# Splitting every product of a two-pass graph kernel into two row halves of the TensorE array

### What is the reference?

```python
x_spec = jnp.einsum('nk,nc->kc', A, x)                  # A^T x
coefs  = jnp.exp(-evals * jnp.clip(t[0], 1e-08, None))[:, None]
y      = jnp.einsum('nk,kc->nc', A, coefs * x_spec)     # A (coefs * A^T x)
r      = x + y
out    = (r - mean(r)) / sqrt(var(r) + 1e-5)            # over the 128 columns
```

### Which lines change?

Each matmul of 128 contraction rows becomes two of 64 rows. The upper half of the partitions goes to one PSUM bank and the lower half to another, so a block holds two banks instead of one. At the block's end ScalarE copies the first bank to `sums` as before, and VectorE adds the second bank to it; only then is the block's sum ready for the transposes. The order and the number of columns of the products stay the same, the number of matmuls and of weight loads doubles.

```diff
--- before.py
+++ after.py
@@ -20,6 +20,8 @@
 UNITS = 2 * PHASE
 RAW = 6
 SPLIT = 3
+HALVES = 2
+ROWS = P // HALVES
 XQ = T * C
 WARM = 40
 EPS = 1e-5
@@ -58,7 +60,7 @@
         std = sb("std", [P, T])
         rstd = sb("rstd", [P, T])
 
-        ps_acc = pb("ps_acc", [P, 2, W])
+        ps_acc = pb("ps_acc", [P, 2, HALVES, W])
         ps_turn = pb("ps_turn", [P, T, C])
         ps_warm = pb("ps_warm", [P, P])
 
@@ -78,6 +80,7 @@
         lo_ready = sem("lo_ready")
         hi_used = sem("hi_used")
         lo_used = sem("lo_used")
+        first_half_ready = sem("first_half_ready")
         sums_ready = sem("sums_ready")
         turned = sem("turned")
         y_hi_ready = sem("y_hi_ready")
@@ -150,7 +153,7 @@
                 act.wait_ge(lo_used, (b + 1) * PER_BLOCK)
                 if b >= 2:
                     act.wait_ge(turned, b - 1)
-                nc.scalar.activation(sums[:, b % 2], ps_acc[:, b % 2], ACT.Copy).then_inc(sums_ready, 1)
+                nc.scalar.activation(sums[:, b % 2], ps_acc[:, b % 2, 0], ACT.Copy).then_inc(first_half_ready, 1)
 
             def round_y(b):
 
@@ -217,6 +220,12 @@
                 nc.vector.tensor_tensor(a_lo[:, u % SPLIT], raw[:, u % RAW], a_hi[:, u % SPLIT].bitcast(F32),
                                         ALU.subtract).then_inc(lo_ready, 1)
 
+            def add_half(b):
+
+                dve.wait_ge(first_half_ready, b + 1)
+                nc.vector.tensor_tensor(sums[:, b % 2], sums[:, b % 2], ps_acc[:, b % 2, 1], ALU.add)\
+                    .then_inc(sums_ready, 1)
+
             def low_y(b):
 
                 dve.wait_ge(y_hi_ready, b + 1)
@@ -274,6 +283,8 @@
                         .then_inc(neg_t_ready, 1)
                 done = u - SPLIT + 1
                 b = done // PER_BLOCK - 1
+                if done >= PER_BLOCK and done % PER_BLOCK == 0:
+                    add_half(b)
                 if done % PER_BLOCK == 1 and b >= 0:
                     if b < BLOCKS:
                         low_y(b)
@@ -282,6 +293,7 @@
                 if done % PER_BLOCK == 2 and b >= BLOCKS:
                     norm_rows(b - BLOCKS)
                 low_unit(u)
+            add_half(2 * BLOCKS - 1)
             add_rows(BLOCKS - 1)
             norm_rows(BLOCKS - 1)
 
@@ -298,9 +310,18 @@
                     last = nc.tensor.transpose(ps_turn[:, m], sums[:, b % 2, m * P:(m + 1) * P], ident[:])
                 last.then_inc(turned, 1)
 
+            def product(u, i, side, part, opens, closes):
+
+                b, k = u // PER_BLOCK, u % PER_BLOCK * T + i
+                for h in range(HALVES):
+                    span = slice(h * ROWS, (h + 1) * ROWS)
+                    mm = nc.tensor.matmul(ps_acc[:, b % 2, h], side[span, k * C:(k + 1) * C],
+                                          part[span, u % SPLIT, i * W:(i + 1) * W],
+                                          start=opens and k == 0, stop=closes and k == N // P - 1)
+                return mm
+
             def unit(u):
                 b, q = u // PER_BLOCK, u % PER_BLOCK
-                acc = ps_acc[:, b % 2]
                 s_hi, s_lo = (x_hi, x_lo) if u < PHASE else (y_hi, y_lo)
                 if q == 0 and b >= 2:
                     pe.wait_ge(sums_ready, b - 1)
@@ -311,21 +332,16 @@
                 if b == BLOCKS:
                     pe.wait_ge(y_lo_ready, q + 1)
                 for i in range(T):
-                    k = q * T + i
-                    tile, cols = slice(k * C, (k + 1) * C), slice(i * W, (i + 1) * W)
                     if u == 0:
                         pe.wait_ge(hi_ready, i + 1)
-                    nc.tensor.matmul(acc, s_hi[:, tile], a_hi[:, u % SPLIT, cols], start=k == 0, stop=False)
+                    product(u, i, s_hi, a_hi, True, False)
                     if b == 0 and i == 0:
                         pe.wait_ge(x_lo_ready, q + 1)
-                    mm = nc.tensor.matmul(acc, s_lo[:, tile], a_hi[:, u % SPLIT, cols], start=False, stop=False)
+                    mm = product(u, i, s_lo, a_hi, False, False)
                 mm.then_inc(hi_used, 1)
                 pe.wait_ge(lo_ready, made(u))
                 for i in range(T):
-                    k = q * T + i
-                    tile, cols = slice(k * C, (k + 1) * C), slice(i * W, (i + 1) * W)
-                    mm = nc.tensor.matmul(acc, s_hi[:, tile], a_lo[:, u % SPLIT, cols], start=False,
-                                          stop=k == N // P - 1)
+                    mm = product(u, i, s_hi, a_lo, False, True)
                 mm.then_inc(lo_used, 1)
 
             pe.wait_ge(identity_ready, 1)
```

### What did one profiled run look like?

The page is one execution under the profiler, slowest core; times in us unless marked ns, Lnnn a source line. Parts: engine busy times, 40 slices in busy tenths (PEclk is TensorE's granted clock), DMA queues, the critical chain, the costliest instruction groups (busy, mean ns, idle before and its releaser), DMA issues.

```text
span 379.5 us, 4291 instructions
## 1 busy us (share of the span) xinstructions
PE 366.2 (96%) x1640; PEld 301.3 (79%) x1640; DVE 325.3 (86%) x285; ACT 267.2 (70%) x198; POOL 0.7 (0%) x6
## 2 busy tenths in 40 slices
PE   8599999999999999999999999999999999999992
PEld 7376888888888888888888888888888888888881
DVE  2499998979879797987979799898999989899883
ACT  4677977868687786868768687586767758766730
POOL 0000000000000000000000000000000000000000
PEclk9899999999999999999999999999999999999998
DMA  7999999999999999999999999989999998999700
GB/s 219 386 417 423 419 422 419 423 419 395 384 400 355 427 339 400 355 363 403 334 427 352 405 347 357 427 304 421 391 395 417 337 420 345 427 390 379 320 29 28
DMA packets 21476, 138.71 MB, mean 365 GB/s; under 512 B 2640, under 2 KB 2640, under 8 KB 5200
## 3 DMA queue, kind: packets, MB, share of 16 engines
q1 hardware_dynamic: 21456, 138.44, 91.8%
HBM read 136.33 MB, written 2.10 MB: 365 GB/s over the span
## 4 chain that ended last, share of the span: by engine, by line
PE 88%; DMA 7%; DVE 2%; ACT 1%; SPq 1%; issue 0%; DVEq 0%
PE ps_acc L327 29%; PE ps_acc L321 29%; PE ps_acc L318 29%; DMA raw<-in_a_cols 7%; PE ps_turn L298 2%; DVE a_lo L217 1%; ACT a_hi L146 1%; SPq L114 0%; DVE rows L257 0%; SPq L106 0%; DVE stat L243 0%; DVE rows L236 0%; ACT sums L153 0%; DVE mean_var L249 0%; ACT std L171 0%
## 5 line engine op out<-in xcount | busy, mean ns | idle before, releaser
L217 DVE TENSOR_TENSOR a_lo<-raw,a_hi 128x2048 fp32r<-128x2048 f32 x127 | 285.8, 2287 | 37.5 <-ACT a_hi L146 36.8
L146 ACT ACTIVATE a_hi<-raw 128x2048 fp32r<-128x2048 f32 x127 | 239.8, 1917 | 48.2 <-PE ps_acc L321 37.8
L318 PE MATMUL ps_acc<-a_hi,x_hi 128*128 128x512 f32 x256 | 101.8, 398 | 4.4 <-ACT a_hi L146 3.5
L321 PE MATMUL ps_acc<-a_hi,x_lo 128*128 128x512 f32 x256 | 100.7, 393 | 0.0
L318 PE MATMUL ps_acc<-a_hi,y_hi 128*128 128x512 f32 x256 | 100.5, 393 | 0.0
L321 PE MATMUL ps_acc<-a_hi,y_lo 128*128 128x512 f32 x256 | 99.9, 390 | 0.0
L327 PE MATMUL ps_acc<-a_lo,x_hi 128*128 128x512 f32 x256 | 69.2, 392 | 0.5 <-DVE a_lo L217 0.2
L327 PE MATMUL ps_acc<-a_lo,y_hi 128*128 128x512 f32 x256 | 68.5, 390 | 0.0
L318 PEld LDWEIGHTS ps_acc<-a_hi,x_hi 128*128 128x128 f32 x256 | 48.6, 190 | 15.5 <-issue 4.1
L327 PEld LDWEIGHTS ps_acc<-a_lo,x_hi 128*128 128x128 f32 x256 | 47.8, 188 | 12.4 <-DVE a_lo L217 2.2
L321 PEld LDWEIGHTS ps_acc<-a_hi,x_lo 128*128 128x128 f32 x256 | 48.7, 190 | 9.7
(11 more groups left out here) (20 smaller groups left out, 47.3 us busy)
## 6 DMA issues: line engine op xcount, KB each, us to landing
raw<-in_a_rows SPq DMA_DIRECT2D x64, 1024.0 KB, 8.3
raw<-in_a_cols SPq DMA_DIRECT2D x63, 1024.0 KB, 8.7
x_raw<-in_x SPq DMA_DIRECT2D x8, 256.0 KB, 10.8
out<-rows SPq DMA_DIRECT2D x8, 256.0 KB, 7.8
raw<-in_a_cols SPq DMA_DIRECT2D x4, 256.0 KB, 5.2
coef<-in_evals SPq DMA_DIRECT2D x1, 16.0 KB, 10.2
t_col<-in_t SPq DMA_DIRECT2D x1, 0.5 KB, 9.2
```

Source lines behind the costliest of these rows:

```text
L146: nc.scalar.activation(a_hi[:, u % SPLIT], raw[:, u % RAW], ACT.Copy).then_inc(hi_ready, 1)
L217: nc.vector.tensor_tensor(a_lo[:, u % SPLIT], raw[:, u % RAW], a_hi[:, u % SPLIT].bitcast(F32), ALU.subtract).then_inc(lo_ready, 1)
L318: nc.tensor.matmul(acc, s_hi[:, tile], a_hi[:, u % SPLIT, cols], start=k == 0, stop=False)
L321: mm = nc.tensor.matmul(acc, s_lo[:, tile], a_hi[:, u % SPLIT, cols], start=False, stop=False)
```

### How long did it take before?

| what | value |
|---|---|
| the profiled execution's own time | 381.32 us |
| its span | 379.5 us |
| TensorE matmul busy | 366.2 us (96%), 1640 instructions |
| TensorE weight load busy | 301.3 us (79%) |
| VectorE busy | 325.3 us (86%) |
| ScalarE busy | 267.2 us (70%) |
| mean granted TensorE clock | 0.993 |
| read from HBM | 136.33 MB, 365 GB/s over the span |

### What was predicted before the run?

The prediction took TensorE to set the time, with the products' pace unchanged. It summed 381.4 us, 0.75 for the last addition and 3.5 for row changes to 385.7, so 386 us, range 369 to 425.

### Faster or slower?

The edit cost 2.1% of the run time.

The changed kernel takes 389.08 us (388.58 to 390.27), the kernel before 381.25 us beside it: a ratio of 1.0213 (95% interval 1.0188 to 1.0238), 7.8 us slower.

The account below looks back on a forecast made before the run.

Parts of the forecast that it names:

- The halves run at the same time and a pair keeps the pace of one matmul: TensorE's products: two 64-row matmuls overlap at 227 ns a pair; the opposite, one after the other, 730 us, got 15%.
- The rival: TensorE's products at full clock: overlapping halves save 13.4 ns on each of 1536, 20.5 us; 370 us; chance of faster 0.27.
- The array drains at each change between 64 and 128 rows: Transposes between halved products: 0.16 us a change, up to 32 times, 5.2 us at most, counted as 3.5.
- The addition costs 0.75 us, at the end alone: VectorE's added sum: 0.75 us at the last block; the other 15 fall where VectorE waits for ScalarE's rounding.
- Four instructions per pair are hidden: TensorE's issue of four instructions for each pair of halved matmuls: taken as hidden, nothing added to the time.

### Why was the prediction right, and where its sum was off?

The main cause of the 7.8 us is the change between 64-row products and 128-row transposes at 15 block boundaries (the transposes come once a block, after its first unit of twelve matmuls): 0.35 us each, 5.3 us. With the addition left out the kernel was still 5.4 us slower than before (386.71 us), and with the transposes halved as well, so that no row change was left, it took 381.37 us, as before. That it is just as before is in part a coincidence: the addition's 2.5 us were still paid, and a block had become 0.13 us shorter than before. The addition makes the other 2.5 us: with two banks and the addition but products of 128 rows it took 383.56 us.

The range of 369 to 425 us was wide enough to hold a gain of 12 us as well as a loss of 44 us, so the time falling in it says little; the steps say more.

- **The halves run at the same time and a pair keeps the pace of one matmul.** Right: a unit, now of 24 matmuls in twelve pairs, takes 2.72 us before and after. Splitting gave nothing, as a 128-row matmul already used all rows: two halves do in 227 ns what one did. The Trainium skill ("TensorE: Matmul & The Clock Gate", Part 3) says that matmuls in different row groups run concurrently, and the trace agrees, with both of a pair in one piece of 0.39 us.
- **The rival: 512 columns at 2.4 GHz are 213.3 ns, and overlapping halves close the 13 ns between that and the pace of 226.7 (370 us).** It did not happen: the pair's pace is 226.7 ns. In the kernel with only the upper matmul of each pair, the few starts at the full clock stand 227 ns apart as well. Why the stream pays those 13 ns at the upper clock stays open.
- **The array drains at each change between 64 and 128 rows, at most 32 x 0.16 = 5.2 us, counted as 3.5.** The mechanism was borne out, the term mis-sized: it measured 5.3 us, at 15 boundaries of two changes each, a little over the upper bound. The 3.5 was a choice between nothing and that bound, with no row for it. Of the 0.35 us, 0.30 goes to the change of rows and 0.05 to the halved products, if these effects add up. Going in costs 0.09 us, coming out 0.23, and 0.02 follows: the loads for the other row shape no longer run ahead under the matmuls (0.22 us ahead before, 0 after). The Trainium skill ("TensorEngine Tiling (Array Packing)", Key Properties) says that changing the tiling mode drains TensorE. The trace agrees as far as it can show it: after, the first load for the transposes begins at 223.82 us, and the record of the last product, whose end is modelled, ends at 223.89. The price is 0.35 us for in and out, and 0.30 us as the mean over the two kernels that mix row shapes, the changed one and one with products of 128 rows and transposes of 64 (383.20 us).
- **The addition costs 0.75 us, at the end alone, and the other 15 fall into idle time of VectorE.** The end was right, with 0.72 us. The other 15 were not all free: the first cost 1.80 us, and 14 were free (with the addition but products of 128 rows, a block took 22.24 us, as before). The step that failed is to read VectorE's wait for ScalarE's rounding, an average over the run, as true of every block. While the loads still set the pace, at the first block, VectorE was at work on its next subtraction (from 40.15 us) when the copied bank was ready (40.59), and in its strict order the addition waited to 42.35. From there to the last transposes the profile shows no wait of TensorE for another engine, so the 1.80 us was never won back.
- **Four instructions per pair are hidden.** Right: 3176 matmuls and 3176 loads instead of 1640 of each left the pace as it was.

The time was 389.08 us where the sum gave 385.7. Of the 3.4 us between them 1.8 are the first addition's wait and 1.8 the boundaries (5.3 less 3.5). The other way go 0.15 us, as the sum began at 381.4 us and the kernel before took 381.25 beside the changed one.

### What carries over to other kernels?

Splitting a full 128-row contraction into row groups bought nothing by itself: the halves share the time of one whole matmul, and a second bank and an addition are to be paid. If row groups are used, use the same row grouping for everything that TensorE interleaves, the transposes too; here four full-height transposes amid halves cost 0.35 us. Before work is called hidden in a consumer's idle time, look at the one occurrence where another resource sets the pace, often the first.

### What did the runs show of the hardware that was not expected?

- With 64 rows alone in use, TensorE was granted 0.50 of its clock from 13 us to the end, at 98% busy, and the kernel took 695.82 us (all four executions within 0.4 us), where the kernel before took 381.16 us beside it. With the other 64 rows working at the same time the clock was 1.00 from 19.5 us on and the time 386.71 us. Twice the matmuls took little over half the time.
- The transposes in two halves of 64 columns are cheaper than whole ones: 0.22 us from the first of them to the next product instead of 0.36, where all neighbours use 64 rows as well. That they are cheaper for streaming 64 columns instead of 128 was not tested alone.
- A block boundary in halves throughout (22.11 us a block) is cheaper than one with whole matmuls (22.24 us), which over 14 blocks gives back 1.8 of the addition's 2.5 us: the kernel took 381.37 us, against 381.30 for the one before beside it.
